# Last rows of the last four tiles moved by SyncE, and a new order of TensorE's sums

## The edit

In the last round the eight copies of the last rows leave ScalarE (L436); SyncE issues eight DMAs for them, of 32 partitions by 512 bytes each, behind its sixteen, and TensorE waits for these before the tail block. In every round the order of TensorE's sums is changed: before, chunk 4, the third block of pairs, chunk 5, the dense inputs, the tail block; after, rounds 0 to 2 sum chunks 4 and 5, the third block, the dense inputs, the tail block, and the last round the third block, the dense inputs, chunks 4 and 5, the tail block.

```diff
--- before.py
+++ after.py
@@ -173,6 +173,7 @@
         summed = sem("summed")
         pool_multiplied = sem("pool_multiplied")
         rows_moved = sem("rows_moved")
+        last_rows_moved = sem("last_rows_moved")
         rows_turned = sem("rows_turned")
         rows_laid = sem("rows_laid")
         pairs_turned = sem("pairs_turned")
@@ -231,6 +232,14 @@
                     sp.dma_start(field_rows[Q * u:Q * (u + 1), first:end, q, :, :].rearrange("p c k b -> p c (k b)"),
                                  rows_T[Q * q:Q * (q + 1), first:end, u, :, :].rearrange("p c k b -> p c (k b)"))\
                         .then_inc(rows_moved, DMA)
+
+            sp.wait_ge(rows_turned, CH * (r + 1))
+            sp.wait_ge(lp_summed, (TAIL + 1) * r)
+            for q in range(QUADS):
+                for u in range(LAST):
+                    sp.dma_start(pair_rows[Q * u:Q * (u + 1), TAIL, q, :, :].rearrange("p k b -> p (k b)"),
+                                 rows_T[Q * q:Q * (q + 1), MOVED, u, :, :].rearrange("p k b -> p (k b)"))\
+                        .then_inc(last_rows_moved, DMA)
 
             sp.wait_ge(scored, ROUNDS)
             sp.dma_start(out.rearrange("b o -> o b"), scores[:, :]).then_inc(stored, DMA)
@@ -506,7 +515,8 @@
                         lay_rows(r, SP_MOVE, q)
                 for u in range(PLACES):
                     lay_pairs(r, 1, u)
-                lay_last_rows(r)
+                if r < ROUNDS - 1:
+                    lay_last_rows(r)
             lay_last_pairs(ROUNDS - 1)
             make_hidden0(ROUNDS - 1)
             make_hidden1(ROUNDS - 1)
@@ -544,7 +554,10 @@
                     pe.wait_ge(w_pair_made, 1)
                 pe.wait_ge(pairs_laid, NPM * r + pair_move_of(c) + 1)
                 if c == TAIL:
-                    pe.wait_ge(rows_laid, NM * (r + 1) - (1 if r == ROUNDS - 1 else 0))
+                    if r < ROUNDS - 1:
+                        pe.wait_ge(rows_laid, NM * (r + 1))
+                    else:
+                        pe.wait_ge(last_rows_moved, DMA * QUADS * LAST)
                     pe.wait_ge(tail_turned, r + 1)
                 n = block_rows(c)
                 for h in range(HALVES):
@@ -581,14 +594,16 @@
                     sum_lz(r, j)
                 for c in range(*PAIR_MOVES[0]):
                     sum_lp(r, c)
-                first, end = MOVES[1]
-                for j in range(first, end - 1):
-                    sum_lz(r, j)
+
+                if r < ROUNDS - 1:
+                    for j in range(*MOVES[1]):
+                        sum_lz(r, j)
                 for c in range(*PAIR_MOVES[1]):
                     sum_lp(r, c)
-
-                sum_lz(r, end - 1)
                 sum_dense(r)
+                if r == ROUNDS - 1:
+                    for j in range(*MOVES[1]):
+                        sum_lz(r, j)
                 sum_lp(r, TAIL)
                 sum_h1(r)
                 sum_logit(r)
```

## The computation

```python
embed = tables[arange(26)[None, :], sparse_inputs]      # 2048 x 26 x 32
p   = einsum('bfe,bge->bfg', embed, embed)              # pairs of fields
l_z = einsum('bfe,feh->bh', embed, w_z)                 # h = 256
l_p = einsum('bfg,fgh->bh', p, w_p)
l_1 = relu(concatenate([l_z + l_p + l_b, dense_inputs], axis=-1))
h   = relu(l_1 @ W1 + b1)                               # 128
return sigmoid(h @ Wf + bf)
```

## The kernel as it stood

| what | value |
|---|---|
| time, median of 3 runs | 597.38 us (597.25 to 598.95) |
| profiled execution: own time, span | 598.99 us, 597.2 us |
| busy in the span | PE 139.2, DVE 418.1, ACT 139.9, POOL 436.5 us |
| chain that ended last | POOL 64%, issue 25%, DVE 8%, ACT 2% |
| granted TensorE clock, mean | 0.668 |

### Its profile

How to read it: one execution, slowest core, us unless ns; L and a number is a source line. 1 busy time by engine, 2 the same in 40 slices (tenths; PEclk the granted TensorE clock), 3 DMA queues, 4 the chain that set the end, 5 groups by cost and what they waited for, 6 DMA issues and landing times.

```text
span 597.2 us, 1661 instructions
## 1 busy us (share of the span) xinstructions
PE 139.2 (23%) x196; PEld 48.7 (8%) x196; DVE 418.1 (70%) x245; ACT 139.9 (23%) x332; POOL 436.5 (73%) x425
## 2 busy tenths in 40 slices
PE   0000000521242200503015510504024310052255
PEld 0000000210010000201001100201001100021021
DVE  3203499989911399989951379998970369998970
ACT  0000007033221125123222113403422210523042
POOL 6777777777777777777777777777777777777820
PEclk9999999856655755756556555665566655585657
DMA  6122332222122231211122222121112222112200
GB/s 144 13 14 13 13 13 13 14 13 15 13 13 14 13 14 11 12 12 12 12 12 13 11 13 12 12 13 12 12 11 12 13 11 12 13 11 12 32 11 1
DMA packets 19448, 9.50 MB, mean 16 GB/s; under 512 B 9824, under 2 KB 19437, under 8 KB 19437
## 3 DMA queue, kind: packets, MB, share of 16 engines
q0 software_dynamic: 13312, 6.84, 21.2%
q1 hardware_dynamic: 6126, 2.57, 1.9%
HBM read 8.85 MB, written 0.01 MB: 15 GB/s over the span
## 4 chain that ended last, share of the span: by engine, by line
POOL 64%; issue 25%; DVE 8%; ACT 2%; PE 1%; DMA 1%; DVEq 0%; ACTq 0%; POOLq 0%
POOL rows L259 64%; DVE prod L308 4%; DVE pairs L326 4%; PE ps_h L551 1%; ACT pair_rows L448 1%; PE ps_h L570 0%; ACT pair_rows L436 0%; DMA raw<-in_r_sparse_inputs 0%; PE ps_end L577 0%; DMA rows<-in_L_rec_tables,which 0%; DVE rows_T L336 0%; ACT pair_rows L458 0%; ACT scores L482 0%; ACT hidden L469 0%; ACT hidden L476 0%
## 5 line engine op out<-in xcount | busy, mean ns | idle before, releaser
L259 POOL DMA_INDIRECT rows<-in_L_rec_tables,which x416 | 425.3, 1022 | 134.3 <-issue 132.1
L308 DVE TENSOR_TENSOR prod<-ps_copy,rows 128x1664 f32<-128x1664 f32 (+12 forms) x103 | 194.4, 1913 | 102.3 <-issue 100.2
L326 DVE TENSOR_REDUCE pairs<-prod 128x76 f32<-128x2432 f32 (+7 forms) x72 | 196.9, 2741 | 0.0
L536 PE MATMUL ps_h<-field_rows,wz 128*128 128x512 f32 x96 | 62.0, 804 | 273.5 <-issue 234.4
L551 PE MATMUL ps_h<-pair_rows,w_pair 96*128 96x512 f32 (+2 forms) x64 | 53.3, 996 | 141.8 <-issue 104.2
L425 ACT COPY field_rows<-rows_T 32x512 f32<-32x512 f32 (+1 forms) x112 | 58.7, 524 | 75.5 <-issue 61.2
L414 ACT COPY ps_copy<-rows 128x128 f32<-128x128 f32 (+2 forms) x59 | 20.7, 350 | 174.2 <-DMA rows<-in_L_rec_tables,which 109.1
L448 ACT COPY pair_rows<-pairs_T 32x256 f32<-32x256 f32 (+1 forms) x96 | 33.5, 349 | 96.1 <-issue 57.9
L336 DVE STREAM_TRANSPOSE rows_T<-rows 128x512 f32<-128x512 f32 (+1 forms) x28 | 18.5, 662 | 49.0 <-issue 24.9
L536 PEld LDWEIGHTS ps_h<-field_rows,wz 128*128 128x128 f32 x96 | 24.1, 261 | 312.7 <-issue 271.4
L551 PEld LDWEIGHTS ps_h<-pair_rows,w_pair 96*128 96x128 f32 (+2 forms) x64 | 18.7, 312 | 173.7 <-issue 151.6
(11 more groups left out here) (23 smaller groups left out, 25.6 us busy)
## 6 DMA issues: line engine op xcount, KB each, us to landing
rows<-in_L_rec_tables,which POOLq DMA_INDIRECT x416
wz<-in_L_rec_w_z SPq DMA_DIRECT2D x1, 768.0 KB
field_rows<-rows_T SPq DMA_DIRECT2D x16, 32.0 KB
w_pair<-in_w_low SPq DMA_DIRECT2D x1, 288.0 KB
w_back<-in_w_high SPq DMA_DIRECT2D x1, 288.0 KB
raw<-in_r_sparse_inputs SPq DMA_DIRECT2D x1, 156.0 KB, 2.2
w<-in_L_rec_W SPq DMA_DIRECT2D x1, 128.0 KB
dense_in<-in_r_dense_inputs SPq DMA_DIRECT2D x1, 104.0 KB
```

What stands on the lines that cost most here:

```text
L259: nc.gpsimd.indirect_dma_start(rows[:, r % 2, f, k, :], None, table_rows, bass.IndirectOffsetOnAxis(ap=which[:, t, f:f + 1], axis=0),).the ...
L308: ins = nc.vector.tensor_tensor(products(n, s)[:, 0:tiles, at:at + g + 1, :], own.broadcast_to([P, tiles, g + 1, E]), rows[:, r % 2, 0:g + ...
L326: nc.vector.tensor_reduce(pairs[:, :, first:end], products(n, s), AX.X, ALU.add).then_inc(summed, 1)
L536: ins = nc.tensor.matmul(ps_h0[:, h, :], wz[:, j, h * P:(h + 1) * P], field_rows[:, j, :, :, :].rearrange("p q t b -> p (q t b)"), start=( ...
```

## A guess before measuring

The prediction took the feeding of the tail block to bound the end: 597.4 + 2.0 (later start behind SyncE's DMAs) + 1.4 (lower clock) = 600.8 us. It forecast 600.7 us, between 596.0 and 603.5 us.

## Timing with the edit

New time over old: 1.0087, so slower.

| | before | after |
|---|---|---|
| time, median of 10 runs each, same chip | 597.38 us (596.97 to 599.80) | 603.51 us (601.25 to 604.03) |
| profiled execution: own time, span | 598.99, 597.2 us | 603.0, 601.2 us |
| tail block starts on TensorE | 584.56 us | 588.06 us |

The ratio after to before is 1.0087, with a 95% interval of 1.0070 to 1.0103: slower by about 0.9%, clear of 1. It agrees with the means (597.86 and 603.04 us), which lie 5.2 us apart; the medians lie 6.1 us apart, as seven of the ten executions before took 597.0 to 597.4 us and three 599.0 to 599.8.

What follows compares the result with a forecast made beforehand.

Steps and rivals of the forecast that it cites:

- the tail block's feeding bounds the end: End of the kernel: TensorE's tail block, released by ScalarE's last copy at 584.56 us, sets when logit and scores follow.
- SyncE's pace sets it after the change: Before the tail block: eight DMAs behind SyncE's sixteen, about 1.35 us each, let it start near 586.6 us.
- forecast: 6 to 10: ScalarE in the last round: taking eight copies off it frees some 6 to 10 us there.
- SyncE and ScalarE are starved of instructions: Late copies and DMAs: ScalarE seems starved after its fetched instructions, about 1.4 us each; SyncE shows the same crawl.
- The delay, forecast as 2.0 us: Tail block on TensorE: starts near 586.6 us, 2.0 us later than before, as it waits for SyncE's DMAs.
- Eight DMAs and two waits: SyncE behind its sixteen DMAs: eight more at about 1.35 us are 10.8 us, two further waits about 1 us.
- The clock, forecast as 1.4 us: Tail block and first matmuls behind it: half clock after TensorE idles some 8 us, an estimated 1.4 us more.
- The sum: Whole kernel: 597.4 + 2.0 + 1.4 = 600.8 us.
- a tail block begun near 580 us: Strongest way to the other side: eight DMAs at 0.6 us, about 592.8 us; faster by over 0.3% had chance 0.14.
- The new order in the first three rounds, put at nothing: Rounds 0 to 2: TensorE's new order is worth nothing, since gathers and VectorE set those rounds.

## Looking back

### Why the kernel got slower, and where the prediction stood

**The main cause.** SyncE's eight new DMAs end too late. They stand behind sixteen others, and they land 1.47 us apart on average. The last one landed at 587.62 us; TensorE's tail block, the last sum of the last round, started at 588.06 us instead of 584.56, and the signal that lets `hidden0` begin came 3.95 us later (591.83 against 587.88 us). With TensorE's new order alone and ScalarE's copies back the kernel took 597.12 us, a ratio of 0.9986 [0.9970, 1.0001], so what is slow is the move to SyncE. In the changed kernel and in four others made from it TensorE started the tail block 0.43 to 0.44 us after the last of the eight had landed, wherever that was between 587.6 and 589.7 us.

**That the tail block's feeding bounds the end, and SyncE's pace sets it after the change.** Held for the kernel after. ScalarE was freed 5.9 us earlier (forecast: 6 to 10), which was worth nothing. SyncE's pace goes by instructions, not by bytes, and it is slow only once SyncE has run for a while: with a quarter of the bytes the last DMA landed at 588.32 us, no earlier; four more waits that were long met put the first of the eight back by 2.73 us, 0.68 us each; and with the sixteen DMAs (and so the rows of chunks 4 and 5) left out the first four of the same eight landed 0.63 us apart and the last three 1.48. The Trainium skill, "Runtime: NRT & Kernel Launch", Instruction fetch mechanics, states that an engine streams its instructions by itself and that the fetch is hidden behind the pace of issue. This case's traces show no fetch that could be the wait: the last packet of the instruction queues stands at 520.42 us in the changed kernel, 45 us before SyncE's pace falls.

**That SyncE and ScalarE are starved of instructions.** This is not shown, and a rival stands. Every execution timed here was recorded by the profiler, and the records come late: SyncE's row of the last DMA starts at 588.42 us, 0.8 us after its data had landed. The recording may itself set the pace of one instruction in about 0.7 us, on ScalarE as on SyncE. No run here was made without it, so the cause of the slow pace stays open, and so does whether the change would cost as much without it.

**The delay, forecast as 2.0 us.** It was 3.5 us at the tail's start, and this is the term that missed most. Eight DMAs and two waits were put at 11.8 us. From the last of the sixteen (574.52 us) to the last of the eight (587.62 us) it was 13.1 us: 2.83 us to the first, waits included, and 10.27 us for the seven others, 1.47 us each on average and not 1.35. TensorE started 0.44 us after the last.

**The clock, forecast as 1.4 us.** The mechanism held: the tail block and the matmuls behind it ran at the lower level, after TensorE had stood idle. But it stood idle for 4.3 us (583.8 to 588.06 us) and not some 8, since its earlier sums had themselves run at the lower level up to 582 us. The size is best read against the kernel with TensorE's new order alone, whose end ran at full clock: from the tail's start to the end of the span it took 10.9 us, and the changed kernel 13.1, so 2.2 us. Only 0.4 us of that lie in the tail block (3.77 us to its signal, and 3.33 at full clock); 1.8 us lie in `ps_h1` (3.80 and 2.00 us). Together with the 3.45 us by which the tail starts later that is the whole 5.7 us between these two traces. Against the profiled execution before, the stretch behind the tail's signal is as long in both (9.3 us), as that one had itself lost its clock by then. How much of the clock's share the typical execution pays is therefore not settled: the means of the two kernels lie 5.2 us apart, the medians 6.1. When five more matmuls filled the idle stretch the matmuls of `ps_h1` took 2.00 us again, but they did so too with TensorE idle for 7.9 us behind four more waits of SyncE, so the filling isn't shown to be the cause, and the timed intervals, 1.0055 to 1.0106 and 1.0070 to 1.0103, overlap.

**The sum.** 600.8 us was added up and 603.51 measured, at the very edge of the range (603.5 us). The direction was right, and so were the two causes, the late DMAs and the clock. The steps that missed are two sizes, 2.0 us for 3.5 and 1.4 us for 2.2 between traces; both were put too low, so they didn't cancel.

**What the prediction had not seen.** It read the kernel before as bound by ScalarE's last copy at 584.52 us, and held that a tail block begun near 580 us would end the kernel at 592.8 us. That was wrong. With SyncE's sixteen DMAs of chunks 4 and 5 left out the tail began at 578.44 us, its signal came at 586.78 instead of 587.88, and the kernel took 598.41 us; from the signal on it lost its clock as well and took 10.2 us, where 7.5 were seen at full clock. TensorE's own signals were the later bound: with TensorE's new order alone those of chunk 4, chunk 5 and the tail came at 587.82, 587.88 and 587.94 us together, though the chunks' matmuls are recorded as over by 582.7. The Trainium skill, "Perfetto Trace Analysis", Tensor Engine Instruction (MATMUL, LD_WEIGHTS), states that the end of a matmul in the trace is computed from its size and not observed. This case agrees: recorded 1.98 us, signal after 3.31 us in the kernel before, and 3.7 against 8.3 us with the sixteen left out. It is not the whole story, as four matmuls of the same shape in `ps_h1` were recorded as 1.98 us with their signal after 2.00, in the kernel with the new order alone. What holds the tail's signal back was not tried.

**The new order in the first three rounds, put at nothing.** Held, by the ratio of 0.9986 of the kernel with the new order alone.

### What to carry to other kernels

Before work goes to an engine that looks idle, lay its instructions end to end at the pace it shows late in its stream, not at the pace of its first few, and count waits too: in these recorded executions a small DMA was some 1.5 us and a met wait 0.68 us of SyncE's time, and fewer bytes made it no shorter. Check a bound by the signal that released the next engine, not by the recorded end of a matmul or the last arrival of its inputs. A start delayed by a few us can cost again through the clock that falls in the gap: here 2.2 us behind a delay of 3.5. Before a slow pace is put down to an engine, time the kernel once without the recording, which was not done here.

### What the runs showed of the hardware

All of this is from recorded executions.

- The first DMAs that SyncE issued after a long wait landed 0.63 us apart and later ones 1.46 to 1.49 us, the same shape in both cases; the change came after four with the sixteen left out, and after about ten of the sixteen in the changed kernel. ScalarE's copies in the kernel before show the like: 0.30 us each at first, later one in 0.7 or 1.4 us.
- SyncE's rows can lag what they record: the last of the eight DMAs had landed at 587.62 us and is recorded as issued at 588.42.
- DMAs of 8 partitions landed 1.67 us apart late in SyncE's stream, those of 32 partitions 1.48 us (one trace each).
- Signals of TensorE can come in a bunch, several us after the recorded end of the matmuls: three within 0.12 us at 587.9 us, for matmuls recorded as ending between about 581 and 586.6 us.
- The clock fell although TensorE had been busy until 0.6 us before, with five matmuls of 13 rows put in: 1.00 until about 587.7 us, 0.50 at the tail's start at 588.16. How long it then stayed at 0.50 differed: `ps_h1` behind the tail took 3.80 us in the changed kernel and 2.00 with five more matmuls or four more waits.
